# Attention to 257 keys: the key copy on VectorE, all row sums from ScalarE's accumulator, a new order of side work

## The edit

The copy of the projected keys from PSUM, with its bias, moves from ScalarE to VectorE, behind the maxima of the step. All four exponentials have their row sums taken by ScalarE's accumulator; before, two had, and VectorE summed the other two. The reciprocals become the first thing in VectorE's step. In ScalarE's step the order was side copies, transposed half, keys, exponentials, values of n + 1; it is now values of n, transposed half, side copies, exponentials. On TensorE the side work goes ahead of the key projection in three of four steps.

```diff
--- before.py
+++ after.py
@@ -2102,7 +2102,6 @@
     N, G, J = 8, 4, 4
     MAIN = SK - 1
     TURNS = B // N
-    SUMMED = 2
     ident, in_group = core.const("ident"), core.const("head_in_group")
     LAST = BPT * G * J
     with Scope(core, name) as sc:
@@ -2142,7 +2141,6 @@
         s_qp, s_q, s_heads = sc.sem("qp"), sc.sem("q"), sc.sem("heads")
         s_kp, s_k, s_vp, s_v = sc.sem("kp"), sc.sem("k"), sc.sem("vp"), sc.sem("v")
         s_score, s_top, s_exp, s_inv, s_unit = sc.sem("score"), sc.sem("top"), sc.sem("exp"), sc.sem("inv"), sc.sem("unit")
-        s_sum = sc.sem("sum")
         s_t0, s_t1, s_ET0, s_ET1, s_pv = sc.sem("t0"), sc.sem("t1"), sc.sem("ET0"), sc.sem("ET1"), sc.sem("pv")
         s_vl, s_v_last, s_last_of = sc.sem("vl"), sc.sem("v_last"), sc.sem("last_of")
         s_el, s_E_last, s_alone, s_begun = sc.sem("el"), sc.sem("E_last"), sc.sem("alone"), sc.sem("begun")
@@ -2382,9 +2380,12 @@
             def step(i, n):
                 if exists(i, n):
                     scores(i, n)
+                if n % 4 != 2:
+                    side(i, n)
                 if exists(i, n + 1):
                     project_keys(i, n + 1)
-                side(i, n)
+                if n % 4 == 2:
+                    side(i, n)
                 if exists(i, n + 1):
                     project_values(i, n + 1)
                 if exists(i, n - 2):
@@ -2430,10 +2431,6 @@
                 if n % 4 == 2 and tile_exists(i, t + 2):
                     turned(i, t + 2)
 
-            def keys(i, n):
-                act.wait_ge(s_kp, i * N + n + 1)
-                act.activation(kT[:, n % 2], psum[:, K_BANK, 0:SK], ACT.Identity, bias=w("bk")).then_inc(s_k, 1)
-
             def second_half(i, n):
                 act.wait_ge(s_t1, i * N + n + 1)
                 if exists(i, n - 2):
@@ -2448,28 +2445,21 @@
                 for g in range(G):
                     if g % 2 == 0:
                         act.wait_ge(s_top, (i * N + n) * 2 + g // 2 + 1)
-                    if g < SUMMED:
-                        act.activation(E[:, n % N, g], psum[:, g, 0:SK], ACT.Exp, bias=negtop[:, n % 2, g:g + 1],
-                                       accum_out=total[:, n % 2, g:g + 1]).then_inc(s_exp, 1)
-                    else:
-                        act.activation(E[:, n % N, g], psum[:, g, 0:SK], ACT.Exp, bias=negtop[:, n % 2, g:g + 1]).then_inc(s_exp, 1)
+                    act.activation(E[:, n % N, g], psum[:, g, 0:SK], ACT.Exp, bias=negtop[:, n % 2, g:g + 1],
+                                   accum_out=total[:, n % 2, g:g + 1]).then_inc(s_exp, 1)
 
             def step(i, n):
-                side_out(i, n - 1)
+                if exists(i, n):
+                    values_out(i, n)
                 if exists(i, n - 3):
                     second_half(i, n - 3)
-                if exists(i, n + 1):
-                    keys(i, n + 1)
+                side_out(i, n - 1)
                 if exists(i, n):
                     exponentials(i, n)
-                if exists(i, n + 1):
-                    values_out(i, n + 1)
 
             turned(0, 0)
             queries(0, 0)
             turned(0, 1)
-            keys(0, 0)
-            values_out(0, 0)
             turns(act, step)
 
         @block.vector
@@ -2507,9 +2497,11 @@
 
             def reciprocals(i, n):
                 dve.wait_ge(s_exp, (i * N + n) * G + G)
-                dve.tensor_reduce(total[:, n % 2, SUMMED:], E[:, n % N, SUMMED:], AX.X, ALU.add).then_inc(s_sum, 1)
-                dve.wait_ge(s_sum, i * N + n + 1)
                 dve.reciprocal(inverse[:, n % 4], total[:, n % 2]).then_inc(s_inv, 1)
+
+            def keys(i, n):
+                dve.wait_ge(s_kp, i * N + n + 1)
+                dve.tensor_scalar(kT[:, n % 2], psum[:, K_BANK, 0:SK], w("bk"), None, ALU.add).then_inc(s_k, 1)
 
             def output(i, t, following):
                 if exists(i, following):
@@ -2558,14 +2550,16 @@
 
             def step(i, n):
                 picks = n % 4 == 3 and tile_exists(i, n // 4 - 1)
+                if exists(i, n - 1):
+                    reciprocals(i, n - 1)
                 if picks:
                     pick(i, n // 4 - 1, (0, 1))
                 if exists(i, n):
                     maximum(i, n)
+                if exists(i, n + 1):
+                    keys(i, n + 1)
                 if picks:
                     pick(i, n // 4 - 1, (2, 3))
-                if exists(i, n - 1):
-                    reciprocals(i, n - 1)
                 if rest is not None and isinstance(i, int) and i == 0 and n == 0:
                     rest[1](dve)
                 if n % 4 == 0 and tile_exists(i, n // 4 + 2):
@@ -2582,6 +2576,7 @@
                 if n % 4 == 3 and tile_exists(i, n // 4):
                     last_values(i, n // 4, n + 1)
 
+            keys(0, 0)
             turns(dve, step, FETCHING + 1 if behind else 1)
         if behind:
             behind.slots.s_got = s_got, gots + 16 * FETCHES // 4
```

## What the kernel has to compute

```python
def _L0_xattn_ref(xq, xkv, Wq, Wkv, Wout, bout):
    ...
    scale = HEAD_DIM ** (-0.5)
    q = (xq @ Wq.T).reshape(B, SQ, NUM_HEADS, HEAD_DIM)
    kv = (xkv @ Wkv.T).reshape(B, SKV, 2, NUM_HEADS, HEAD_DIM)
    k, v = (kv[:, :, 0], kv[:, :, 1])
    att = jax.nn.softmax(jnp.einsum('bxhd,byhd->bhxy', q, k) * scale, axis=-1)
    x = jnp.einsum('bhxy,byhd->bxhd', att, v).reshape(B, SQ, H)
    return x @ Wout.T + bout
```

## Where the time went without the edit

| what | value |
|---|---|
| median of 3 executions | 4162.91 us |
| the profiled execution, its span | 4164.6 us |
| busy over the span | TensorE 84%, VectorE 67%, GpSimd 60%, ScalarE 58% |
| a_cross: first and last scores | 18.0 and 521.1 us |
| e_cross: first and last scores | 2256.7 and 2778.7 us |
| t_cross: first and last scores | 3041.3 and 3552.8 us |
| maxima (L2500), VectorE, per half | 0.69 us, x256 in each of the three |
| weights times reciprocal (L2230), GpSimd | 1.90 us, x128 in each of the three |
| copy of the second transposed half (L2441), ScalarE | 0.64 us |
| granted TensorE clock, 100 to 530 us | 1.00 |
| granted TensorE clock, 3040 to 3300 and 3300 to 3550 us | 0.98 and 1.00 |

### One profiled run, no edit

The page is one execution under the profiler, slowest core; times in us unless marked ns, Lnnn a source line. Parts: engine busy times, 40 slices in busy tenths (PEclk is TensorE's granted clock), DMA queues, the critical chain, the costliest instruction groups (busy, mean ns, idle before and its releaser), DMA issues. The chain is left out here.

```text
span 4164.6 us, 119555 instructions
## 1 busy us (share of the span) xinstructions
PE 3511.5 (84%) x44674; PEld 2459.8 (59%) x44674; DVE 2778.5 (67%) x6958; ACT 2398.5 (58%) x5931; POOL 2491.4 (60%) x2841
## 2 busy tenths in 40 slices
PE   7999959999999669698598899988589999786866
PEld 5666637777677447455366666655366666453444
DVE  6888856666666423377445998866778888663655
ACT  6777725555555334287123777754567777553633
POOL 6666657776676553475424777655456666755733
PEclk9999979999999779898698999989689999887978
DMA  2111010000000122101122111110011111000023
GB/s 70 35 35 38 27 67 5 7 10 10 6 7 2 50 63 76 52 19 44 53 71 59 46 40 35 38 63 3 2 40 36 33 37 32 2 2 6 2 83 95
DMA packets 90545, 145.87 MB, mean 35 GB/s; under 512 B 10113, under 2 KB 66817, under 8 KB 89665
## 3 DMA queue, kind: packets, MB, share of 16 engines
q1 hardware_dynamic: 79936, 119.72, 8.9%
q0 software_dynamic: 10240, 20.99, 1.7%
HBM read 109.61 MB, written 31.06 MB: 34 GB/s over the span
## 5 line engine op out<-in xcount | busy, mean ns | idle before, releaser
L2230 POOL TENSOR_TENSOR t_cross_E<-t_cross_E,t_cross_inverse 128x1028 f32<-128x1028 f32 x128 | 243.1, 1899 | 166.6 <-DVE t_cross_inverse L2512 166.6
L2230 POOL TENSOR_TENSOR a_cross_E<-a_cross_E,a_cross_inverse 128x1028 f32<-128x1028 f32 x128 | 243.1, 1900 | 157.2 <-DVE a_cross_inverse L2512 157.2
L2230 POOL TENSOR_TENSOR e_cross_E<-e_cross_E,e_cross_inverse 128x1028 f32<-128x1028 f32 x128 | 243.4, 1902 | 137.9 <-DVE e_cross_inverse L2512 137.5
L3063 PE MATMUL l_psum<-l_ffn_w,l_hidden 128*128 128x128 f32 x1536 | 214.9, 284 | 3.0 <-POOL l_hidden L2936 3.0
L3063 PEld LDWEIGHTS l_psum<-l_ffn_w,l_hidden 128*128 128x128 f32 x1536 | 192.3, 193 | 29.9 <-issue 22.5
L3056 PE MATMUL l_psum<-l_hT,l_ffn_w 128*128 128x512 f32 x384 | 204.2, 635 | 0.9 <-ACT l_hT L3120 0.9
L2500 DVE TENSOR_REDUCE t_cross_negtop<-t_cross_psum 128x2 f32<-128x514 f32 x256 | 165.4, 687 | 50.5 <-PE t_cross_psum L2314 49.1
L2500 DVE TENSOR_REDUCE a_cross_negtop<-a_cross_psum 128x2 f32<-128x514 f32 x256 | 165.1, 686 | 41.1 <-PE a_cross_psum L2309 39.3
L2500 DVE TENSOR_REDUCE e_cross_negtop<-e_cross_psum 128x2 f32<-128x514 f32 x256 | 164.8, 685 | 37.4 <-PE e_cross_psum L2309 35.8
L2915 POOL TENSOR_SCALAR l_normed<-inner,l_moments,l_rstd 128x128 f32<-128x128 f32 x192 | 175.1, 921 | 14.8 <-POOL l_rstd L2909 14.8
L3219 DVE TENSOR_TENSOR inner<-l_psum,inner 128x512 f32<-128x512 f32 x48 | 33.2, 691 | 213.9 <-PE l_psum L3048 213.9
(11 more groups left out here) (757 smaller groups left out, 11792.6 us busy)
## 6 DMA issues: line engine op xcount, KB each, us to landing
a_cross_context<-context SPq DMA_DIRECT2D x32, 546.0 KB, 3.5
e_cross_context<-context SPq DMA_DIRECT2D x32, 546.0 KB, 3.5
t_cross_context<-context SPq DMA_DIRECT2D x32, 546.0 KB, 3.5
u_moe_weights<-pack_u_moe SPq DMA_DIRECT2D x1, 5633.0 KB
slots<-l_blank SPq DMA_DIRECT2D x6, 832.0 KB, 12.1
a_moe_x_slots<-slots SPq DMA_DIRECT2D x26, 192.0 KB
slots<-a_moe_y_slots SPq DMA_DIRECT2D x26, 192.0 KB
c_moe_x_slots<-slots SPq DMA_DIRECT2D x26, 192.0 KB
```

Source lines behind the costliest of these rows:

```text
L2230: pool.tensor_tensor(E[:, n % N], E[:, n % N], spread(inverse[:, n % 4], SK, 2), ALU.mult).then_inc(s_unit, 1)
L3063: last = pe.matmul(psum[:, D_BANK, t * P:(t + 1) * P], hidden[:, f, t * P:(t + 1) * P], c.ffn((NF + f) * P), start=(f == 0 and t == 0), st ...
```

## Timing with the edit

New time over old: 0.9888, so faster.

| kernel | median of 4 executions | lowest to highest |
|---|---|---|
| before | 4162.25 us | 4160.37 to 4163.27 |
| changed | 4112.76 us | 4109.33 to 4115.78 |

The ratio is 0.9888 with a 95% interval of 0.9875 to 0.9900: the change takes 49.5 us off, 1.2%. The profiled execution of the changed kernel has a span of 4107.5 us.

A forecast was written before the change was run, and what follows sets the result against it. A ring of ScalarE exponentials, TensorE scores and VectorE maxima ties elements, with TensorE waits in the long one; 0.135 us per element over 384 elements takes 52 us off, giving 4111 us, range 4070 to 4155.

The forecast's parts named there:

- the main term of the sum: Element with long side work falls from 4.46 to 3.92 us: 0.54 us off every four, 52 us over 384 elements.
- separate gains that add: Key copy leaving ScalarE in the ring, and earlier reciprocal in the long side-work element; the latter called the second gain.
- about 0.2 us back for two more reads on the ring: ScalarE's two more accumulator reads of 0.21 us, half of each hidden behind the next exponential.
- The 0.4 us said to come off the ring with the key copy: ScalarE no longer waits for the key projection and copies keys before exponentials; 0.4 us off the ring.
- the other three elements are nearly bound by TensorE: Elements without the long side work, of every four; said to be nearly bound by TensorE, no gain summed.
- the danger that the forecast named as its strongest other way: Side copies behind ScalarE's 0.64 us copy: half the elements lose 0.5 us net, 44 us slower, 4207 us; slower 0.11.
- The sublayer with the mask gives less: Masked attention sublayer has more TensorE work, so gains less than the others; no size given.

## Afterwards

### Why the prediction was right in the time, and where its reasons were off

The time forecast, 4111 us, lies 2 us from the measured 4112.76 us. That it is so close is luck: the main term of the sum holds, but more than half of it was lost again in other elements, and what made up for that came from places the sum does not have.

**The main cause.** One element in four (n % 4 = 1) carried long side work, and in its step TensorE had two waits: 0.39 us until ScalarE had copied the second half of the transposed weights out of the bank that the key projection needs, and 0.15 us until GpSimd had the weights of the last key, whose factor came late because VectorE's reciprocal stood behind the maxima and a row sum. The forecast had 0.54 us off every four elements, as the long step falls to the mean. The step went from 4.45 to 3.83 us, 0.62 us, and both waits are gone. With the reciprocal alone put back late in the changed kernel TensorE waited 0.76 us for the weights, that step returned to 4.42 us, no other moved, and the kernel took 4183.4 us, slower than before (ratio 1.0066). So without the early reciprocal nothing of the gain is left. In the kernel before, the early reciprocal by itself took only 0.20 us off this step: the other wait stood.

**It works only together with the key copy on VectorE.** The forecast treated the two as separate gains that add. They do not. In a_cross, four elements took ("new orders" are those of ScalarE and TensorE in the change):

| key copy on | reciprocal | sums on ScalarE | long step | four |
|---|---|---|---|---|
| ScalarE | late | 2 | 4.45 | 15.81 (before) |
| ScalarE | early | 2 | 4.25 | 15.97 |
| ScalarE | late | 4 | 4.26 | 16.30 |
| ScalarE | early | 4 | 4.26 | 16.30 |
| ScalarE | early | 4, new orders | 4.58 | 17.15 |
| VectorE | late | 2 | 4.68 | 16.14 |
| VectorE | late | 4, new orders | 4.42 | 16.20 |
| VectorE | early | 2, new orders | 3.69 | 15.62 |
| VectorE | early | 4, new orders | 3.83 | 15.61 (changed) |
| VectorE | early | 4, TensorE's old order, side copies early | 4.07 | 15.51 |

While ScalarE copies the keys in the old orders, its copy of the transposed half comes late and TensorE's wait of 0.39 us for it stays: the long step takes 4.25 us even when the weights are in time. With the key copy moved that wait is gone (in the kernel of the last row 0.21 us of it is left), but with the reciprocal late the wait for the weights grows to 0.76 or 0.79 us, and the step takes 4.4 to 4.7 us. Each single part made four elements slower than before. The new orders need the moved copy too (4.58 us with the copy on ScalarE), and by the last row they add nothing to it as they stand; the two parts with both old orders in full were not run. In the kernel as a whole the reciprocal early by itself gave 0.3%, from another place (below); the key copy moved by itself cost 0.9%.

**The accumulator reads.** The forecast had about 0.2 us back for two more reads on the ring (the round from scores over maxima and exponentials to the next scores), taking half of each as hidden. The trace agrees: exponentials with a read start 0.45 us apart, those without 0.36 us, so a read of 0.205 us costs 0.09 us. With the key copy on ScalarE, two more reads cost 0.23 us in n % 4 = 0 (3.68 to 3.91). With the copy moved, two or four sums made 15.62 and 15.61 us: nothing, since the row sum they replace stood ahead of the maxima. The 0.4 us said to come off the ring with the key copy showed nowhere as a gain by itself.

**The step that failed: "the other three elements are nearly bound by TensorE" and keep their time.** In a_cross they took back 0.42 of the 0.62 us: n % 4 = 0 went from 3.56 to 3.68 and n % 4 = 3 from 3.96 to 4.26 us. The second is the danger that the forecast named as its strongest other way, and put at nothing in its sum: ScalarE's side copies now stand behind its copy of 0.64 us, VectorE's picks wait for one of them ahead of the maxima, and the maxima start 1.21 us after the scores (0.86 before). With the side copies put ahead of that copy the maxima start 0.87 us after the scores, the step takes 3.91 us, n % 4 = 1 falls to 3.69, and the kernel takes 4070.1 us (ratio 0.9791). The 0.12 us of n % 4 = 0 are by the trace a wait of TensorE's second transposes for the key copy, which now comes behind the maxima: they start 2.52 us after the scores (2.29 before), and the copy ends at 2.47 us. No run takes this wait away by itself.

**What filled the gap.** All but the first 56 elements of e_cross gave 18.5 us from first to last scores (4.6 in a_cross, 5.7 in e_cross, 8.2 in t_cross), 0.23 us per four elements, not the 0.54 us of the sum. 19 us more came from the first 56 elements of e_cross (238.1 to 219.1 us), where VectorE adds gathered rows besides and has the least room; at most 3 of them are a lower granted clock in the profile of before. The forecast did not look at that stretch. The reciprocal is at work there too: early in the kernel before it took 226.3 us, late in the changed kernel 233.3 us. Starts and drains of the three sublayers gave some 6 us (43.8 - 37.5); with the reciprocal alone late in the changed kernel 5 of them were lost again. With a_cross, e_cross and t_cross at 6.8, 27.6 and 9.4 us, these account for 43.8 of the 49.5 us, by one profile of each kernel; the rest is within the interval of the ratio (42 to 52 us). With the change in e_cross alone the kernel took 20 us less (13 to 27 us), which fits a large share of this sublayer but does not settle its size.

**"The sublayer with the mask gives less"** was wrong by the profile: four elements gave 0.21 us there and 0.20 us in a_cross, and the whole sublayer 8.2 and 4.6 us, some 2 us of the 8.2 by the clock.

TensorE's granted clock was 1.00 in both kernels between 200 and 400 us and does not enter the difference there. TensorE's busy share hardly tells the three versions apart:

```profile
200.00:400.00 200.00, 189.68 (x2063) 133.73 (x2056) 167.06 (x368) 151.95 (x491) 134.73 (x137) 1.00 0.11 36
```
```profile
200.00:400.00 200.00, 190.83 (x2075) 136.68 (x2075) 155.22 (x370) 145.36 (x549) 135.99 (x141) 1.00 0.11 36
```
```profile
200.00:400.00 200.00, 197.01 (x2150) 141.06 (x2149) 159.64 (x382) 149.18 (x565) 140.54 (x144) 1.00 0.12 39
```

These are the busy times by stretch of before, changed, and changed with side copies first; the columns are the stretch and its length, busy us (and instructions) of TensorE's matmuls and weight loads, VectorE, ScalarE and GpSimd, then the granted clock, the DMA share and GB/s. TensorE was busy for 95% in the first and still had 4% to give: four elements went from 15.81 to 15.12 us, and its idle time from 10.3 to 3.0 us of 200. The Trainium skill says in "Perfetto Trace Analysis", Identifying the Most-Contended Engine, that the busy share of matmuls is no good measure of how near TensorE is to its limit. These rows do not bear that out: what TensorE gave is about what it had been idle. What the mean hides is where: before, its recorded waits in a_cross were 0.54 us in n % 4 = 1 and 0.17 us in n % 4 = 3, and next to none in the other two. "Nearly bound by TensorE" was true of those two, and said nothing of the waits that the change would bring.

### What to carry to other kernels

In a pipeline that turns once per element, price every phase of the turn by itself (here n % 4): a part that shortens one phase can lengthen another, and the mean hides both. When two waits end close together in the same phase, removing one brings little or nothing until the other goes too, so try such parts together as well as alone. When work is moved in an engine's in-order list, follow each small copy to who waits for it: two copies of 0.3 us put ahead of one of 0.64 us were worth 1.0%, nearly as much as the change (1.1%).

### What was not expected of the hardware

- The key copy, 128 x 257 from PSUM in fp32, took 0.476 us on ScalarE and 0.477 us on VectorE (medians). By the cycle table of the Trainium skill, "VectorE: DVE Perf Modes", the section on the TRN2 errata, an estimate is (120 + 257) / 0.96 = 393 ns for VectorE and (172 + 257) / 1.2 = 358 ns for ScalarE. The rows are longer on both, and the estimate is met by the time from one start to the next: 393 ns from VectorE's key copy to what follows it at once, 357 ns between two exponentials without an accumulator read on ScalarE, 373 ns behind its key copy.
- An accumulator read has a row of 0.20 us but pushes the next exponential by less: in the kernel before two exponentials without it fill 0.84 us together, and start 0.36 us apart, while those with it start 0.45 us apart; each is 0.47 us long. On the ring two reads more cost 0.23 us.
- The profiled execution of before had 9.5 us in the routed experts (327.5 against 318 us) that no other profile here repeats. A difference of two single profiles is good for a stage only if that stage was changed, or was seen more than once.
